# Block attention of a second layer: V in its natural layout, weighted sums in 32x32 tiles, block transposes on VectorE, turns written out, slot constants on GpSimd

### Which function is being tuned?

```python
x = _L0_conv_ref(x, ...)
t = _to_tokens(x)                                   # (4, 4096, 128)
# _L1_attn_ref on _ln_t(t), BS = 32, H = 4, hd = 32
block_node = x_blk.mean(axis=2, keepdims=True)
kv = jnp.concatenate([x_blk, block_node], axis=2)
q, k, v = ...                                       # x_blk @ qkv_w + qkv_b, kv @ qkv_w + qkv_b
scores = jnp.einsum('bnqhd,bnkhd->bnqkh', q, k) * scale + w_bias[None, :, :, :, None]
scores = jnp.where(mask == 0, neg, scores)
attn_probs = jax.nn.softmax(scores, axis=3)
gate = jnp.where(mask[0] == 0, 0.0, w_bias[..., None] * gate_w[:, 0] + gate_b)[None]
out = jnp.einsum('bnqkh,bnkhd->bnqhd', attn_probs + gate, v).reshape(B, N, C)
t = t + out @ proj_w + proj_b
t = t + _L1_ffn_ref(_ln_t(t), ...)
```

### Which lines change?

Block attention becomes a pipeline of four (g, f = g - 1, s = g - 2, e = g - 3), written out without a loop. V is made in its natural layout (tokens on partitions) by 4 matmuls of 128 columns. The combined weights are transposed in 32x32 blocks by VectorE in place of a matmul with the identity and a copy by ScalarE. The weighted sums are 64 matmuls with 32x32 stationary tiles in place of 16 matmuls against the block diagonal of V. GpSimd does the last multiplication of the layer norm and the sum of gate and node share. Bias and gate are worked out by GpSimd at the end of its work beside layer 0. The loads of layer 1 stand in the same block as its work, x in 16 parts with a semaphore each; the list tiles of the edge stage lie in a buffer that another tile used.

```diff
+def slot_bias_and_gate(nc, ctx, t, a, scratch_v, scratch_m):
...
+    def program(pool):
...
+        own.inc(pool.tensor_scalar(gw[:, 2, :], gw[:, 2, :], 1.0 / BS, None, ALU.mult))
...
+        for h in range(HEADS):
+            own.inc(pool.tensor_scalar(gate[:, :, h, :], m[:, :, :], gw[:, 1, h:h + 1], gw[:, 2, h:h + 1],
+                                       ALU.mult, ALU.add))
+            own.inc(pool.tensor_scalar(tmp[:, :, :], w[:, :, :], gw[:, 0, h:h + 1], None, ALU.mult))
+            own.sync()
+            own.inc(pool.tensor_tensor(gate[:, :, h, :], gate[:, :, h, :], tmp[:, :, :], ALU.add))
+            own.sync()
+    return program
...
+    def norm(self, eng, g, p):
+        eng.wait_ge(self.rstd, g + 1)
+        eng.tensor_tensor(self.xh[:, p, :], self.xc[:, p, :], self.rs[:, :], ALU.mult).then_inc(self.normed, 1)
...
+    def load_x(sp, n):
+        W, each = B * N // X_PARTS, X_PARTS // B
+        sp.dma_start(t["x_of"](n), mid[n // each][:, n % each * W:(n % each + 1) * W]).then_inc(t["x_in"][n], 16)
...
-        sp.dma_start(gw[:, 1, :], row(a["gate_b"], HEADS)).then_inc(loaded, 16)
-        sp.dma_start(t["w1"][:, :], a["qkv1_w"]).then_inc(loaded, 16)
+        load_x(sp, 0)
+        sp.dma_start(t["w1"][:, :], a["qkv1_w"]).then_inc(t["l1_in"], 16)
...
+        for n in range(1, X_PARTS):
+            load_x(sp, n)
...
+    qb, kb, vb = t["M"][:, 1, :], t["O"][:, 0, :], t["O"][:, 1, :]
+    four = t["S"][:, :, :].rearrange("p a (b n) -> p (a b) n", b=2)
+    sbk, avb, pjb = four[:, 3, :], four[:, :, 0:128], four[:, 0, :]
...
+        for g in TURNS:
+            f, s, e = g - 1, g - 2, g - 3
+            if live(s):
+                pe.wait_ge(q_taken, s + 1)
+                pe.wait_ge(k_taken, s + 1)
+                pe.wait_ge(s_taken, s)
+                if s > 1:
+                    pe.wait_ge(av_taken, s - 1)
+                for n in range(NBLK):
+                    k, r = n // 4, n % 4 * BS
+                    last = pe.matmul(sbk[r:r + BS, k * 128:(k + 1) * 128], q_t[:, s % 2, n * BS:(n + 1) * BS],
+                                     kexp[:, s % 2, n, :, :].rearrange("p h k -> p (h k)"), start=True, stop=True)
+                last.then_inc(s_ready, 1)
...
-                for n in range(NBLK):
-                    for h in range(HEADS):
-                        last = pe.matmul(vb[h * BS:(h + 1) * BS, n * D:(n + 1) * D],
-                                         xh[:, n * BS:(n + 1) * BS],
-                                         w1[:, 2 * C + h * D:2 * C + (h + 1) * D], start=True, stop=True)
+                for k in range(QT):
+                    last = pe.matmul(vb[:, k * C:(k + 1) * C], xh[:, k * 128:(k + 1) * 128], w1[:, 2 * C:3 * C],
...
             if live(e):
                 pe.wait_ge(mixed, e + 1)
-                pe.wait_ge(ct_taken, e)
+                pe.wait_ge(added, e)
+                pe.wait_ge(s_taken, min(e + 2, GROUPS))
                 for k in range(QT):
-                    last = pe.matmul(ctb[:, k * 128:(k + 1) * 128],
-                                     mix[:, k, :, :].rearrange("p h k -> p (h k)"), t["ident"][:, :],
-                                     start=True, stop=True)
-                last.then_inc(ct_ready, 1)
-            if live(f):
-                pe.wait_ge(qk_taken, (f + 1) * 2)
-                pe.wait_ge(s_taken, f)
-                for n in range(NBLK):
-                    r = n % 4 * BS
-                    last = pe.matmul(sbk[r:r + BS, n // 4 * C:(n // 4 + 1) * C], q_t[:, n * BS:(n + 1) * BS],
-                                     kexp[:, 1 - p, n, :, :].rearrange("p h k -> p (h k)"), start=True, stop=True)
-                last.then_inc(s_ready, 1)
-            if live(e):
-                pe.wait_ge(ct_taken, e + 1)
-                pe.wait_ge(added, e)
-                for n in range(NBLK):
-                    last = pe.matmul(avb[:, n * BS:(n + 1) * BS], vexp[:, p, n, :],
-                                     ct[:, n * BS:(n + 1) * BS], start=True, stop=True)
+                    for r in range(4):
+                        rows = slice(r * BS, (r + 1) * BS)
+                        for h in range(HEADS):
+                            last = pe.matmul(avb[h * D:(h + 1) * D, r, k * BS:(k + 1) * BS],
+                                             v_n[rows, e % 3, k, h * D:(h + 1) * D], mix_t[rows, k, h, :],
+                                             start=True, stop=True)
                 last.then_inc(av_ready, 1)
...
         def weights(e):
...
-            own.sync()
-            own.inc(dve.tensor_tensor(mix[:, :, :, :], mix[:, :, :, :], t["gate"][:, columns(e, 0, QT), :, :],
-                                      ALU.add))
-            own.sync()
-            dve.tensor_tensor(m3, m3, wide(5), ALU.add).then_inc(mixed, 1)
-            assert own.n == OWN_MIX
...
+            mixing.inc(dve.reciprocal(small[:, 4, :], small[:, 3, :]))
+            mixing.sync()
+            dve.scalar_tensor_tensor(small[:, 5, :], small[:, 2, :], 1.0 / BS, small[:, 4, :], ALU.mult, ALU.mult) \
+               .then_inc(node, 1)
+            mixing.inc(dve.tensor_tensor(m3, c3, wide(small[:, 4, :]), ALU.mult))
+            dve.wait_ge(spread, e + 1)
+            mixing.sync()
+            mixing.inc(dve.tensor_tensor(m3, m3, share[:, :, :], ALU.add))
+            dve.wait_ge(av_ready, e)
+            mixing.sync()
+            dve.transpose(mix_t[:, :, :, :].rearrange("p k h c -> p (k h c)"), mix[:, :]).then_inc(mixed, 1)
...
+        for g in TURNS:
+            f, s, e = g - 1, g - 2, g - 3
+            if g == 0:
+                ln.dve_center(dve, 0, 0)
             if live(e):
                 weights(e)
+            if live(s):
+                shifted_scores(s)
...
                 dve.wait_ge(v_ready, f + 1)
-                for h in range(HEADS):
-                    rows = slice(h * BS, (h + 1) * BS)
-                    last = dve.tensor_tensor(vexp[rows, 1 - p, :, h * D:(h + 1) * D],
-                                             vb.rearrange("p (n d) -> p n d", d=D)[rows, :, :],
-                                             t["bv1"][rows, :].rearrange("p (o d) -> p o d", o=1)
-                                             .broadcast_to([D, NBLK, D]), ALU.add)
...
-            if live(f):
-                if live(f - 1):
-                    dve.wait_ge(mixed, f)
-                shifted_scores(f)
-            if live(g):
-                ln.dve_norm(dve, g, p)
+                if f > 2:
+                    dve.wait_ge(av_ready, f - 2)
+                dve.tensor_tensor(v_n[:, f % 3, :, :], vb.rearrange("p (k c) -> p k c", k=QT),
+                                  t["bv1"][:, :].rearrange("p (o c) -> p o c", o=1).broadcast_to([128, QT, C]),
+                                  ALU.add).then_inc(v_taken, 1)
...
+    @block.gpsimd
+    def _(pool):
...
+        pool.memset(kexp[:, :, :, :, :], 0.0).then_inc(made, 1)
...
+        for g in TURNS:
+            f, s, e = g - 1, g - 2, g - 3
+            if live(e):
+                at = e % GPI * QT
+                pool.wait_ge(node, e + 1)
+                pool.wait_ge(mixed, e)
+                pool.tensor_tensor(share[:, :, :], t["gate"][:, at:at + QT, :, :].rearrange("p k h c -> p (k h) c"),
+                                   wide(sm[:, e % 2, 5, :]), ALU.add).then_inc(spread, 1)
+            if live(g):
+                if g > 1:
+                    pool.wait_ge(v_ready, g - 1)
+                ln.norm(pool, g, g % 2)
...
             if live(e):
                 act.wait_ge(av_ready, e + 1)
                 act.wait_ge(proj_ready, e)
-                act.activation(av[:, :], avb, ACT.Identity).then_inc(av_taken, 1)
```

More of the change, by code:

```diff
@@ L711, in edge_lists @@
     keys = sb("list_keys", [128, LIST])
-    li = [sb(f"list_i{n}", [128, LIST], I32) for n in range(5)]
+    li = [rc[:, :, :, :].rearrange("p a b e -> p (a b e)")[:, n * LIST:(n + 1) * LIST] for n in range(5)]
     ebase = sb("list_ebase", [128, GRPS, KEEP])
@@ L808, in _ @@
         dve.wait_ge(taken, PIECES + GRPS + LEAD)
-        place, slot, none, row = (li[n][:, :] for n in range(4))
+        place, slot, none, row = li[0:4]
         bits = keys[:, :].bitcast(I32)
@@ L987, in _, with sem, sb @@
         dve.tensor_scalar(t["t_idx"][:, :], t["t_edge"][:, :], -1.0, 0.0, ALU.add, ALU.max)
-def gather_values(nc, ctx, t, a, scratch_v):
+def slot_bias_and_gate(nc, ctx, t, a, scratch_v, scratch_m):
+    def sem(name):
+        return ctx.enter_context(nc.semaphore("slot_" + name))
+    def sb(name, shape, dt=F32):
+        return ctx.enter_context(nc.sbuf_tensor(name, shape, dt))
+    loaded, own_sem = sem("loaded"), sem("own")
+    TT = N // 128
+    w, m, tmp = sb("slot_w", [128, TT, BS]), sb("slot_m", [128, TT, BS]), sb("slot_tmp", [128, TT, BS])
+    diag, gw = sb("diag", [128, BS]), sb("gate_wb", [128, 3, HEADS])
+    def program(pool):
+        own = Steps(pool, own_sem)
+        for dst, src in ((w, scratch_v), (m, scratch_m)):
```

(182 more changed lines are left out.)

143 lines of the change are left out of this document (30 added, 113 removed).

### Where does the old version spend its time?

How to read it: one execution, slowest core, us unless ns; L and a number is a source line. 1 busy time by engine, 2 the same in 40 slices (tenths; PEclk the granted TensorE clock), 3 DMA queues, 4 the chain that set the end, 5 groups by cost and what they waited for, 6 DMA issues and landing times. The chain is left out here.

```text
span 5365.0 us, 142310 instructions
## 1 busy us (share of the span) xinstructions
PE 4655.8 (87%) x59202; PEld 2097.1 (39%) x59202; DVE 4326.8 (81%) x8823; ACT 2486.6 (46%) x2723; POOL 1899.3 (35%) x2252
## 2 busy tenths in 40 slices
PE   0007999999999999999999999999999959998888
PEld 0001444444433333333444444444444426663343
DVE  9997778777788888888777787777778448878998
ACT  0000555555555555555555555555555635541111
POOL 3206666666611111113666666666660000000000
PEclk9996999999999999999999999999999978888999
DMA  9902000000022222221000000000000020000000
GB/s 386 424 6 54 12 16 19 18 20 21 16 80 84 85 84 85 86 86 49 21 16 16 16 17 20 15 16 11 9 13 9 10 80 0 0 1 12 18 16 18
DMA packets 162643, 263.21 MB, mean 49 GB/s; under 512 B 85576, under 2 KB 111952, under 8 KB 148816
## 3 DMA queue, kind: packets, MB, share of 16 engines
q1 hardware_dynamic: 77744, 119.52, 6.7%
q0 software_dynamic: 73872, 68.61, 5.1%
q10 hardware_dynamic: 10512, 67.44, 3.0%
HBM read 144.82 MB, written 85.26 MB: 43 GB/s over the span
## 5 line engine op out<-in xcount | busy, mean ns | idle before, releaser
L373 DVE TENSOR_REDUCE mx<-M 128x1 f32<-128x512 f32 x4096 | 2701.4, 687 | 627.3 <-PE M L86 598.7
L244 ACT ACTIVATE probs<-S 128x1024 f32<-128x1024 f32 x2048 | 2098.1, 1024 | 1659.0 <-PE S L86 1642.1
L86 PE MATMUL M<-k_stack,q_stack 96*32 96x512 f16 x16384 | 1754.6, 387 | 52.9 <-DVE mx L373 32.1
L86 PE MATMUL S<-q_stack,k_stack 97*32 97x512 f16 x16384 | 1313.0, 379 | 8.1 <-PEq L1660 6.9
L1004 POOL DMA_INDIRECT gval<-in_edge_values,gidx x1024 | 970.8, 948 | 342.9 <-issue 342.9
L304 PE MATMUL O<-probs,v 128*32 128x512 f32 x8192 | 1091.4, 593 | 0.6 <-ACT o_sums L232 0.3
L315 PE MATMUL O<-probs,ones 128*32 128x512 f32 x8192 | 1091.4, 592 | 0.0
L86 PEld LDWEIGHTS M<-k_stack,q_stack 96*32 96x32 f16 x16384 | 514.6, 94 | 1005.5 <-DVE mx L373 548.5
L86 PEld LDWEIGHTS S<-q_stack,k_stack 97*32 97x32 f16 x16384 | 520.0, 97 | 811.7 <-issue 571.1
L838 POOL DMA_INDIRECT slot_table<-ev,idx x640 | 623.9, 975 | 240.3 <-issue 240.3
L634 PE MATMUL M<-mv,gmat 128*128 128x8 f32 x2 | 0.6, 356 | 406.8 <-DVE mv L611 406.8
(11 more groups left out here) (181 smaller groups left out, 3288.2 us busy)
## 6 DMA issues: line engine op xcount, KB each, us to landing
slot_table<-edge_zero ACTq DMA_DIRECT2D x64, 1024.0 KB, 20.2
edge_rc<-in_edges SPq DMA_DIRECT2D x32, 1024.0 KB, 9.9
list<-slot_table POOLq DMA_DIRECT2D x128, 256.0 KB, 3.3
slots<-slot_table POOLq DMA_DIRECT2D x128, 256.0 KB, 3.3
gval<-in_edge_values,gidx POOLq DMA_INDIRECT x1024
x_norm<-in_x SPq DMA_DIRECT2D x62, 256.0 KB
k_stack<-stage SPq DMA_DIRECT2D x384, 32.0 KB
q_stack<-stage SPq DMA_DIRECT2D x384, 32.0 KB
```

Of the source, the lines that this page charges most:

```text
L86: last = pe.matmul(out[r:r + D, :], stationary[:, r:r + D], moving, **flags)
L244: act.activation(t["probs"][:, (g * self.STEPS + s) % PROBS, :], t["S"][:, s % 2, :], ACT.Exp, scale=SCALE) \
L373: dve.reduce_max(t["mx8"][:, block % 2, row, kc:kc + 1], bank, AX.X).then_inc(self.m_taken, 1)
```

### What were the times without the change?

| | before |
|---|---|
| median of 3 runs | 5359.98 us (5353.59 to 5367.11) |
| the profiled execution | 5366.66 us, its span 5365.0 us |
| PE busy over the span | 4655.8 us (87%) |
| DVE busy over the span | 4326.8 us (81%) |
| ACT, POOL busy over the span | 2486.6 us (46%), 1899.3 us (35%) |
| 4600 to 4700 us, inside block attention: PE, DVE, ACT busy, granted clock | 96.69, 82.47, 54.19 us of 100, 0.90 |

### What was predicted before the run?

VectorE was taken to set block attention's turn, at 10.5 us with waits. Savings of 33 us at the entry and 109 us in block attention made 142 us off 5360: 5220 us predicted, range 5170 to 5275 us.

### Did it help?

Run time went down by 1.5%.

The changed kernel took 5277.24 us (median of 4 runs, 5272.55 to 5278.42) against 5356.78 us (4 runs, 5345.0 to 5367.11): a ratio of 0.9851, interval 0.9829 to 0.9873, so about 80 us or 1.5% faster. The prediction of 5220 us, with a range up to 5275, was too low by 57 us. The spans of the two profiled executions differ by more than the medians, 5365.0 - 5270.7 = 94.3 us: that of before was one of its slower runs, that of after its fastest.

A forecast was written before the change was run, and what follows sets the result against it.

The forecast's parts named there:

- The entry: Start of layer 1: constants ready and one sixteenth of x enough to begin; 15 us instead of 48, about 33 saved.
- The busy time of a turn: Block attention: TensorE busy about 8.7 us a turn, VectorE's instructions summing to about 9 us after 11.5.
- The terms named for TensorE: TensorE's turn loses 3.8 us of wide sums, 1.1 of transposes; small sums cost 1.3, V 1.1; about 8.7 left.
- VectorE now sets the turn ... I take 10.5 us: Block attention: VectorE's about 9 us plus waits for GpSimd, mean and projection make a turn of 10.5 us, after 13.3.
- About 20 us for filling the longer pipeline: Block attention: about 20 us of filling on top of 32 turns, 356 us for the stage, 109 less.
- The way to end slower: Block attention: GpSimd's additions on VectorE's path and instruction supply stretch a turn to 16 us, 5394 us total; slower 0.03.

### Why was the prediction wrong?

The kernel became about 1.5% faster, 80 us by the medians (94.3 us by the two profiled executions), where 142 us had been forecast. The gain has two parts. The entry of layer 1, from the last addition of layer 0 to the first centring, takes 9.1 us instead of 48.0: it starts on one sixteenth of x, which is worth 21.8 us (with TensorE waiting for all of x it took 30.9 us), and finds its constants ready. And a turn of block attention, the time from one addition to x to the next, takes 11.8 us in the mean instead of 13.7. TensorE had been busy for 13.1 us of that turn and is now busy for 9.0, VectorE for 10.8 and now 8.8: V's bias is one instruction of 0.68 us instead of four of 0.69, and the weighted sums take 1.4 us instead of 3.8. That these shorter busy times made the turn shorter is read from the traces; no run put one of them back.

What was missing against the forecast is mainly one wait. The fourth part of the weighted sums shares a PSUM bank with the scores, and TensorE waits for VectorE to have read them. With that part in another bank and the wait gone, the 31 turns took 323.0 us in place of 365.2, and with only the wait put back 365.8 us. Point by point:

- **The entry**, forecast at 33 us saved, gave 38.8 us: the right direction and cause, a little low.
- **The busy time of a turn** came out near the forecast. TensorE was to be busy for 8.7 us and VectorE for about 9: over the 31 turns it was 9.0 and 8.8 us in the mean, and in a turn at the upper clock 8.51 and 9.20 us, with 10.48 us for the turn where 10.5 had been said. There is some luck in it. The terms named for TensorE, with the 1.3 us of the old V matmuls gone too, leave 9.1 us and not 8.7 of a turn of 13.3 us for 96.69% of which it had been busy. And the 9.20 us hold 0.96 us that nobody had counted: one of VectorE's additions of 128x16 took 1.13 us beside GpSimd's multiplication instead of 0.17.
- **"VectorE now sets the turn ... I take 10.5 us" is the first step that failed.** It holds for the 8 turns of 31 at the upper clock; the mean was 11.8 us, so that 31 turns cost 365.2 us and not 325.5. The step counted durations and left out a wait that stands in the diff, `pe.wait_ge(s_taken, ...)`: TensorE may not begin the sums before VectorE has read the next group's scores. That puts the sums, the mean and the projection behind VectorE's work, and TensorE has no slack left. At the upper clock this costs little (10.48 us a turn with the wait, 9.9 to 10.6 without it). But where the clock was at its lower level, the mean and the projection took 2.08 and 1.92 us instead of 1.12 and 1.02, and the turn grew with them: 13 turns of 11.0 to 12.5 us are 20 us above 10.48 each. In six more turns TensorE also stood still for 2.0 to 2.5 us in or right behind the sums, for no reason that the profile shows (a standstill): they took 13.6 to 14.4 us, another 21 us. Without the wait (323.0 us, 10.4 us a turn, the kernel 5235.74 us) there was no such standstill, a turn at a mean clock of 0.73 took 10.44 us, and two of the 31 still took about 12.
- **"About 20 us for filling the longer pipeline" is the second.** Outside the 31 turns the forecast has 30.5 us, one more turn and the 20. It took 46.2 us: 38.2 us from the first centring to the first addition to x (4335.35 to 4373.50) and 8.1 us from the last addition to the experts. The centrings of the filling stand at 4335.35, 4342.55, 4351.94 and 4361.79 us: these first turns, with one to three groups in flight, took 7.2 to 9.9 us, hardly less than a full one. They are a chain through four engines, the first of them at a granted clock of 0.50. The prediction's own figures held a warning: 32 turns of 13.3 us are 426 us of the 465 of the kernel before, which leaves about 40 us for filling and emptying a pipeline of three stages (33.1 us of it before the first addition).
- The two together are 39.7 + 15.7 = 55.4 us, which is 411.4 - 356.
- **The way to end slower** named GpSimd's work on VectorE's path and the supply of instructions. GpSimd had a part in the turn: with the norm's multiplication or the sum of gate and node share back on VectorE a full-clock turn went from 10.48 to 10.12 and 10.18 us. The standstills had a part too, whatever they are, but they came and went with the wait for the bank.

What stays open is what a standstill is. The one read most closely begins with a transfer of instructions. These are the windows of the changed kernel around it, with busy times of TensorE, its weight loads, VectorE, ScalarE and GpSimd, then the granted clock, DMA share and GB/s:

```profile
4582.50:4582.75 0.25, 0.25 (x41) 0.25 (x27) 0.25 (x1) 0.00 (x0) 0.25 (x1) 0.50 0.00 0
4582.75:4583.00 0.25, 0.17 (x12) 0.05 (x3) 0.25 (x1) 0.00 (x0) 0.25 (x1) 0.50 0.24 66
4583.00:4583.25 0.25, 0.00 (x0) 0.00 (x0) 0.25 (x1) 0.00 (x0) 0.25 (x1) 0.50 0.00 0
```

Three more (ends at 4463.05, 4499.59 and 4523.83 us) likewise begin within 0.35 us of such a transfer. But such a transfer is not enough to bring one. In the turn at the upper clock, where the sums ran from 4571.07 to 4572.35 us without a break, one falls into them too:

```profile
4572.00:4572.50 0.50, 0.50 (x41) 0.46 (x28) 0.50 (x1) 0.19 (x2) 0.28 (x1) 1.00 0.15 33
```

That TensorE ran out of instructions is the reading nearest to hand, and it is argued, not shown: the transfers do not say for which engine they are, no run changed the supply alone, and none explains why the kernel without the wait has not a single standstill. By the Trainium skill, "Runtime: NRT & Kernel Launch", section "Instruction fetch mechanics", the sequencer fetches ahead in blocks of 16 KiB and that is mostly hidden; the queue for instructions moved 0.08 MB in 5 packets between 4560 and 4602 us, which fits the size, and if the reading is right, up to 2.5 us of it was not hidden here.

### What carries over to other kernels?

When a change regroups PSUM, list for every bank who must have finished before the next writer, and lay the waits along the turn, not only the durations: one shared bank cost 42 us here, half as much as the whole change gained. A wait that leaves TensorE no slack costs little while the clock is up (10.48 us a turn) and much when it is down (about 12 us, where a turn without the wait took 10.44); look at single turns with their granted clock, since a mean of 11.8 us hid turns of 10.5 and 14.4 us. And price the filling of a short pipeline by its first turns as a chain through all engines, and against what the filling of the kernel before had cost (33.1 us here), not as a fraction of a full turn.

### What did the runs show of the hardware?

- An addition of 128x16 on VectorE took 0.175 us alone and up to 1.14 us beside a GpSimd multiplication of 128x512, which itself took mostly 1.27 us and up to 1.79 us (in the kernel with two filling matmuls); VectorE does the same operation in 0.68 us.
- Added work made the kernel faster: two matmuls a turn on TensorE, whose result nobody reads, took 12.6 us off the 31 turns (365.2 to 352.6 us), and 9.2 us in the kernel with the bank apart (323.0 to 313.8 us).
- More of it did not help: with a third, the stretches in which TensorE stood still for 1.5 us or more without a reason in the profile went from 8 to 11, and 9.8 of the 12.6 us were lost again.
